# A graph network kernel: residual rows of the fifth sparse layer added by TensorE in the PSUM bank instead of by VectorE, with two shifts in the order of the preparation work

### Which function is being tuned?

```python
def _cheb_layer(h, src, dst, dinv, W, b):
    hn = h * dinv[:, None]
    agg = segment_sum(hn[src], dst, num_segments=N_NODES)
    x1 = -(agg * dinv[:, None])
    return concatenate([h, x1], axis=-1) @ W + b
...
h = tanh(_cheb_layer(x, ..., W1, b1))
for _ in range(3):
    h = tanh(_cheb_layer(h, ..., W2, b2))
L0 = _cheb_layer(h, ..., W3, b3)
...
for i in range(3):
    e = edge_attr @ Wl[i] + bl[i]
    agg = segment_sum(relu(h[src] + e), dst, num_segments=n)
    h = leaky_relu((h + agg) @ W[i] + b[i])          # slope 0.01
...
x = _layernorm(x + L0(x))
x = _layernorm(x + L1(x))
```

### What was edited?

Three things change. (1) In L5 TensorE multiplies the residual rows by the identity into bank `pd` (512 columns, one more matrix product per block, 25 in all), and the four turned blocks are accumulated over them; ScalarE copies the bank to the rows tile, where VectorE added the bank and the residual rows before. The wait for the loaded residual rows moves from VectorE to TensorE. G3, the other phase with such a sum, stays with VectorE. (2) The product and the eviction that sum up the "unsorted" flag are walked two slots later by TensorE and ScalarE; VectorE's comparison stays where it was. (3) The x-row gathers and their stores are laid 4 slots apart instead of 3.5, from slot 210 instead of 230.

```diff
-PREP_COLUMNS, PREP_X = 6, 23
+PREP_COLUMNS, PREP_X = 6, 21
...
-    prep = {(0, 1): ["check"], (1, 0): ["flag"], (1, 6): ["sort"]}
+    prep = {(0, 1): ["check"], (1, 0): ["flag"], (1, 2): ["flag_sum"], (1, 6): ["sort"]}
...
-        prep.setdefault(divmod(10 * PREP_X + 7 * b // 2, 10), []).append(("gather_x", b))
-        prep.setdefault(divmod(10 * PREP_X + 7 * b // 2 + 12, 10), []).append(("store_x", b))
+        prep.setdefault(divmod(10 * PREP_X + 4 * b, 10), []).append(("gather_x", b))
+        prep.setdefault(divmod(10 * PREP_X + 4 * b + 12, 10), []).append(("store_x", b))
...
 # TensorE
-                if what == "flag":
+                if what == "flag_sum":
                     pe.wait_ge(violations_made, 1)
                     pe.matmul(pb[0:1, 0:SR], column_of_ones[:COLS, :], violations[:, :],
                               start=True, stop=True).then_inc(violations_summed, 1)
...
                 pe.wait_ge(row_halves, halves_after(n - 1))
+                if ph == L5:
+                    pe.wait_ge(res_in[q], RES_AT[n])
+                    pe.matmul(pd[:, :], ident[:, :], res[q][:, :], start=True, stop=False)
+                    for j in range(ST):
+                        last = pe.matmul(pd[:, j * D:(j + 1) * D], new[q][:, 0, j * SR:(j + 1) * SR], ident[:, :],
+                                         start=False, stop=j == ST - 1, is_transpose=True)
+                    last.then_inc(back_turned, 2)
+                    return
                 turn_back(pd, new[q][:, 0, :], ST, SR).then_inc(back_turned, 2)
...
 # ScalarE
-                if what == "flag":
+                if what == "flag_sum":
                     act.wait_ge(violations_summed, 1)
...
-                if ph in NORMED:
+                if ph == G3:
+                    return
+                if ph == L5:
+                    for v in range(2):
+                        act.wait_ge(rows_out[v], after_phase(ROWS_OUT_AT, ph - 1, v))
+                    wait(act, normed_out[b % 4], 16 * (b // 4))
+                    act.wait_ge(back_turned, 2 * n + 2)
+                    act.activation(rows_tile(ph, b), pd[:, :].rearrange("p (j f) -> p j f", f=D), ACT.Copy
+                                   ).then_inc(row_halves, 1)
                     return
...
 # VectorE
-                if ph in NORMED:
+                if ph == G3:
...
-                    if ph == L5:
-                        for v in range(2):
-                            dve.wait_ge(rows_out[v], after_phase(ROWS_OUT_AT, ph - 1, v))
-                        wait(dve, normed_out[b % 4], 16 * (b // 4))
-                    else:
-                        dve.wait_ge(y_mm, 2 * PAIRS)
-                        dve.wait_ge(mm_done, 2 * number(L5, 0))
+                    dve.wait_ge(y_mm, 2 * PAIRS)
+                    dve.wait_ge(mm_done, 2 * number(L5, 0))
                     dve.wait_ge(back_turned, 2 * n + 2)
                     dve.wait_ge(res_in[q], RES_AT[n])
                     dve.tensor_tensor(out=rows_tile(ph, b), in0=pd[:, :].rearrange("p (j f) -> p j f", f=D),
                                       in1=res_rows[q], op=ALU.add).then_inc(row_halves, 1)
```

### What did one profiled run look like?

How to read it: one execution, slowest core, us unless ns; L and a number is a source line. 1 busy time by engine, 2 the same in 40 slices (tenths; PEclk the granted TensorE clock), 3 DMA queues, 4 the chain that set the end, 5 groups by cost and what they waited for, 6 DMA issues and landing times. The chain is left out here.

```text
span 3005.2 us, 38382 instructions
## 1 busy us (share of the span) xinstructions
PE 2732.9 (91%) x11730; PEld 1888.9 (63%) x11730; DVE 1980.1 (66%) x5036; ACT 2047.8 (68%) x3525; POOL 1394.7 (46%) x1339
## 2 busy tenths in 40 slices
PE   7789999999998999999999999999888798998773
PEld 5557777777766665667777776777544465554431
DVE  4787787777766743356656665666588565667764
ACT  5457777767765677667767775677466787786765
POOL 0005777772777200044315342444353663757676
PEclk9899999999999999999999999999999899999886
DMA  2233222223454355456655665666676687896442
GB/s 67 78 84 73 61 62 70 54 61 101 141 157 146 108 182 203 169 169 226 221 173 188 214 217 161 195 211 203 204 243 207 187 262 217 262 288 189 144 140 96
DMA packets 462536, 483.55 MB, mean 161 GB/s; under 512 B 45564, under 2 KB 378641, under 8 KB 462330
## 3 DMA queue, kind: packets, MB, share of 16 engines
q1 hardware_dynamic: 414332, 388.95, 41.1%
q0 software_dynamic: 48000, 92.14, 11.0%
HBM read 251.34 MB, written 229.80 MB: 160 GB/s over the span
## 5 line engine op out<-in xcount | busy, mean ns | idle before, releaser
L927 POOL DMA_INDIRECT got<-h_tab,h_idx x400 | 412.2, 1031 | 885.9 <-DMA h_tab<-new_rows 427.0
L1290 ACT ACTIVATE h_t<-mm,b_s 128x512 f32<-128x512 f32 x784 | 494.3, 683 | 320.9 <-PE mm L1061 320.6
L1732 DVE TENSOR_TENSOR low<-h_t,high 128x1024 fp32r<-128x1024 f32 x264 | 321.9, 1220 | 297.0 <-ACT high L1294 296.6
L1061 PE MATMUL mm<-high,w_hi 128*128 128x512 f32 (+1 forms) x1056 | 452.5, 429 | 1.3 <-ACT high L1294 1.3
L1061 PE MATMUL mm<-high,w_lo 128*128 128x512 f32 (+1 forms) x1056 | 415.1, 393 | 0.0
L1061 PE MATMUL mm<-low,w_hi 128*128 128x512 f32 (+1 forms) x1056 | 287.1, 394 | 15.4 <-DVE low L1732 15.3
L1061 PE MATMUL mm<-h_t,w_s 128*128 128x512 f32 (+1 forms) x632 | 291.4, 596 | 0.0
L1294 ACT ACTIVATE high<-h_t 128x1024 fp32r<-128x1024 f32 x264 | 279.6, 1059 | 8.4
L927 POOL DMA_INDIRECT got<-g_tab,g_idx x200 | 216.3, 1081 | 143.8 <-DMA g_tab<-new_rows 69.6
L1761 DVE TENSOR_TENSOR_SCAN agg<-keep,agg,pa 128x512 f32<-128x512 bf16 x125 | 159.7, 1277 | 140.3 <-PE pb L1051 140.2
L1741 DVE SCALAR_TENSOR_TENSOR y_t<-y_t 128x512 f32<-128x512 f32 x252 | 172.9, 686 | 113.2 <-ACT y_t L1307 112.5
(11 more groups left out here) (239 smaller groups left out, 6473.5 us busy)
## 6 DMA issues: line engine op xcount, KB each, us to landing
state_x<-new SPq DMA_DIRECT2D x100, 512.0 KB, 5.0
h_tab<-new_rows SPq DMA_DIRECT2D x100, 512.0 KB, 5.9
state<-state_x SPq DMA_DIRECT2D x100, 512.0 KB
g_tab<-new_rows SPq DMA_DIRECT2D x100, 256.0 KB, 3.9
x_t<-in_x_turned SPq DMA_DIRECT2D x97, 256.0 KB, 4.2
y_in<-y_tab SPq DMA_DIRECT2D x69, 256.0 KB, 4.4
out_x<-y_in SPq DMA_DIRECT2D x69, 256.0 KB, 2.7
y_tab<-z_rows SPq DMA_DIRECT2D x65, 256.0 KB, 2.8
```

The costliest lines, as they stand in the source:

```text
L927: pool.indirect_dma_start(out=to, out_offset=None, in_=table, in_offset=bass.IndirectOffsetOnAxis(ap=index, axis=0)).then_inc(done, 16)
L1061: last = pe.matmul(to[:, 0:cols], w, m, start=begin and i == 0, stop=end and i == len(weights) - 1)
L1290: last = act.activation(h_t[q][:, i, 0:c], mm[q][i][:, 0:c], ACT.Tanh, bias=bias[:, i:i + 1])
L1732: dve.tensor_tensor(out=low[q][:, :, 0:c], in0=h_t[q][:, :, 0:c], in1=high[q][:, :, 0:c].bitcast(f32), op=ALU.subtract).then_inc(h_low, 1)
```

### How long did it take before?

| | before |
|---|---|
| time, median of 3 runs | 3004.16 us (3002.48 to 3008.34) |
| profiled execution, its own time | 3007.28 us |
| span of the profile | 3005.2 us |
| PE (TensorE) busy | 2732.9 us, 91% |
| VectorE (DVE) busy | 1980.1 us, 66% |
| ScalarE (ACT) busy | 2047.8 us, 68% |
| GpSimd (POOL) busy | 1394.7 us, 46% |
| granted TensorE clock, mean | 0.962 |

### What happened to the run time?

About level: a run takes 0.21% less time than it did.

| | before | after |
|---|---|---|
| time, median | 3004.86 us (20 runs, 2999.49 to 3008.53) | 2999.22 us (20 runs, 2987.84 to 3008.84) |
| ratio | | 0.9979, 95% interval 0.9970 to 0.9987 |
| profiled execution, its own time | 3007.28 us | 2994.21 us |
| PE busy | 2732.9 us | 2744.8 us |
| DVE busy | 1980.1 us | 1965.9 us |

The change made the kernel 5.6 us faster by the medians, 0.21% by the ratio. They say where the parts of the change act, not how large the mean gain is.

The account below looks back on a forecast made before the run. In L5 no engine was full, VectorE the tighter in its loop with TensorE; after the flag PE was near its limit. 3004.2 - 3 (L5) - 4 (flag) - 1 (x rows) = 2996 us, 8 times in 10 between 2985 and 3008.

Parts of the forecast that it names:

- the sign: Whole kernel: chances given were faster 0.53, within 0.2% 0.33, slower 0.14.
- its gain for the x rows: x-row stage: the store queue waits 180.3 us but PE lost little; an earlier, wider spread gains about 1 us.
- its L5 term: L5: moving 25 adds off VectorE to TensorE and ScalarE gains an estimated net 3 us.
- the term for the flag: Flag comparison: PE's 4.2 us standstill goes when the sum is walked two slots later; 4 us gained.
- a risk only: Slower case, about 3012 us: x-row stores hold back loads; L5's 11 us products and 5 us waits fall on PE's path.
- four products of 0.43 us each: L5 on TensorE: four products end within 1.88 us, so 25 added products cost 11 us at most.
- TensorE's gaps: L5: part of the added products falls into PE's gaps of 8 us in 50.
- 17 us less work on VectorE would shorten the loop: L5: VectorE loses 25 adds, 17.3 us; its shorter queue gives the loop something, counted within the net 3 us.

### Why the time came out where the prediction put it, although two of its three terms were wrong

**The main cause of the 5.6 us is the wider spacing of the x-row stores, 22 us gained, less the 12 us that the L5 part costs, 6 to 8 of them by late residual rows.** With the x rows moved alone the kernel took 2982.5 us, 22 us below the 3004.4 us of before. With the L5 part alone it took 3016.5 us, 12 us above it. The prediction, 2996 us within 2985 to 3008, had the sum, the sign and the range, and that was luck: its gain for the x rows was 21 us too small and its L5 term 15 us too good, two errors that nearly offset each other. Only the term for the flag came out about as forecast.

**The x rows: the term "PE lost little there, about 1 us gained" was mis-sized; it is 22 us.** The prediction saw that the store queue waited 180.3 us for gathers and held that PE did not feel it. PE felt it twice. The load of y rows that TensorE needs stands behind a store in SyncE's queue, and the store waits for its gather; in the trace of before PE waited 15.5 us in two pieces for those loads, up to 8.5 us each. Around them, in 29 us, it was busy for 15.3 us at a granted clock of 0.63 and 0.66. A pair of node blocks has ten slots and took 28.1 us here ((836.06 - 667.17) / 6 from pair 22 to 28), so stores 3.5 slots apart were asked for every 9.9 us, while in the trace they went out every 11.0 us ((1003.9 - 739.9) / 24). The gathers set that pace: GpSimd issued them back to back and began a new block of them every 11.1 us ((989.0 - 745.7) / 22). The queue fell behind a little with each, until a load came too late. At 4 slots, 11.3 us, it keeps pace: with only the spacing widened the kernel took 2982.3 us and PE had no wait for y rows in that stage. An earlier start added nothing to that: GpSimd's idle 54.7 us with the late start cost no time. Whether the earlier start would have helped at the old spacing was not run.

The total of the queue's waits, from which the prediction started, told little: with both x-row edits it still waited 171.6 us for the gathers, against 180.3 us. What changed is what stood behind it when it waited.

**L5: "about 3 us gained" was wrong in sign; it is 12 us lost.** The prediction took the five microseconds that VectorE waited for residual rows as the price of the same wait on TensorE, and named that as a risk only. TensorE comes to the point earlier than VectorE did: in before, the turn of a block began 2.9 us ahead of VectorE's add (median of 24 blocks, 0.8 to 5.8 us). So its wait is longer: 15.2 us in nine waits with the L5 part alone, 26.4 us in ten when TensorE only waits and VectorE still adds. That second kernel has neither the products nor the evictions and took 3016.6 us, as long as with the whole L5 part. So the wait can cost 12 us by itself. The equal total does not show that it is the same 12 us in both kernels, as TensorE spent the L5 stretch differently:

| L5 stretch, us | length | TensorE busy | not busy |
|---|---|---|---|
| before | 173.8 | 137.2 | 36.6 |
| the wait alone | 182.9 | 137.9 | 45.1 |
| the L5 part alone | 185.2 | 157.3 | 27.9 |
| the L5 part, rows loaded ahead of the state | 173.1 | 151.2 | 21.9 |
| the product alone | 171.8 | 150.8 | 21.0 |

With the wait alone TensorE stood 8.5 us longer. With the L5 part it stood 8.7 us less, as other waits shrank, but worked 20 us more. The late rows are what a further run took away: with two loads of SyncE's queue in the other order TensorE waited 6.1 us for residual rows, and the kernel took 3009.0 us, 6 to 8 us less than with the L5 part as it is in the change. That much of the 12 us is shown to be theirs. The other 4 to 5 us stayed, beside the 6.1 us of waits.

The loads are late by what stands ahead of them in the queue. In eight of the nine waits of the L5 part alone (14.4 of the 15.2 us) the queue had last stood, for 1.8 to 7.7 us, at the store of an earlier block's normed rows, which ScalarE had not scaled yet; then the load of a state was issued, and then the rows. Only at the first block (0.8 us) did the load of the state ahead wait for a product of TensorE. The rows' load went out 1.1 us after that store in the mean of the eight blocks, and landed 5.3 us later; with the two loads swapped these were 0.4 and 4.5 us.

Everything in TensorE's program stands behind such a wait, gin products too. The Trainium skill says, in TensorE: Matmul & The Clock Gate, "The mechanism", that matmuls start and end in strict program order; the trace agrees, no matmul behind a waiting one began before it (the gin product at 2221.01 us came after the turn at 2220.58 us). On VectorE the same lateness was mostly hidden, as it came to the add later for other work: 5.0 us of waits in six of 25 blocks.

**The products were priced at half.** The prediction read four records within 1.88 us as four products of 0.43 us each, 11 us for 25. A float32 product of 512 columns leaves two records. In the changed kernel L5 has 50 for 25 products, and in the L5 part alone the next turn begins 0.86 us after the product (2226.18 to 2227.04 us at full clock). That makes 21.5 us in all, not 11:

```profile
L1212 PE MATMUL pd<-res,ident x50: 592/592/1193, 2142.2 to 2311.1; 128*128 128x512 f32 x50
```

The Trainium skill, FP8 and Floating Point Precision, "TensorE Precision Notes", says that true FP32 takes four passes through the array. The trace agrees in kind: a product of float32r tiles starts 0.23 us after the one before it, and the float32 one takes 0.86 us, 3.7 times as long.

Even so little of the price fell on the path. With the product alone added the kernel was 4.0 us slower (ratio 1.0013, interval 1.0002 to 1.0024), a fifth of 21.5 us: most of it went into TensorE's gaps, as the prediction said. The gaps were not only those for VectorE's sums, whose waits fell by 5.7 us (12.4 us before, 6.7 us then). The waits for ScalarE's scaled rows also fell, from 7.6 to 2.0 us (2100 to 2400 us), and over the whole L5 stretch TensorE stood 15.6 us less. That 17 us less work on VectorE would shorten the loop did not show: VectorE was busy for 43 of 50 us before and 34 to 37 after, and L5 took 173.8 us before, 171.8 us with only the products added and all adds left on VectorE, and 173.1 us with the adds gone and the two loads swapped.

**The flag: 4 us predicted.** PE's 4.2 us wait for the comparison went, and pair 2 began 3.6 us earlier in the traces of the whole change and of the flag alone. At pair 22, ahead of the other two parts, the three traces with the flag moved are 4.0 us ahead of the seven without, in the mean, and do not overlap with them. In the time of the runs the flag alone gave 3 us, with an interval of the ratio (0.9981 to 1.0002) that holds no effect too. So the 4 us are there early in the kernel; how much of them reaches the end is not settled.

**What stays open.** The parts add up to about 2990 us, and the whole change took 2999.2 us in one set of runs and 2996.1 us in another. The two traces of it come from executions at the fast end of its runs and show the parts in full, so where the other 6 to 9 us go is not known. No run had two of the three parts without the third, which would tell which pair does not add up. This leftover also helped the prediction: without it the two errors would have left the time near 2990 us. The 4 to 5 us that are left of the L5 cost with the two loads swapped agree in size with the products' 4 us, but no trace locates either.

### What carries over to other kernels?

A wait is priced by when the engine that takes it over arrives there, not by what the engine that gives it up lost: look up when the awaited transfer is issued and what stands ahead of it in its queue. A queue that waits a lot may cost nothing for long and then 10 us at once, so follow what stands behind the wait, and compare the rate at which the plan asks for the work with the rate at which it is done. When two kernels lose the same time, or a total comes out as forecast, look at the parts before believing that the reason is the same: run each alone, and split a stretch into time busy and time not busy.

### What did the runs show of the hardware?

The granted clock fell during the longer stalls of TensorE, and the first work behind them ran at the lower of its two levels. In before, the waits of 7.0 and 8.5 us ended at 841.24 and 941.52 us; the two stretches behind them at a granted clock of 0.50, which is 1.2 of 2.4 GHz (stretch, length, PE, PEld, DVE, ACT, POOL, clock, DMA share, GB/s):

```profile
841.20:846.70 5.50, 5.46 (x15) 4.48 (x16) 0.00 (x0) 0.60 (x1) 4.28 (x5) 0.50 0.36 99
941.50:945.70 4.20, 4.18 (x8) 2.15 (x9) 0.00 (x0) 0.60 (x1) 3.29 (x4) 0.50 0.36 108
```

Products of float32r tiles started 0.43 us apart at 845.14 us, instead of the usual 0.23 us, and from 946 us on at 0.23 us again. In after, behind a wait of 3.57 us, the clock was 0.50 too (2229.5 to 2231.5 us), and the two records of the identity product took 2.05 us, where they take 1.02 us otherwise:

```profile
2229.49 2.05 PE L1212 MATMUL pd<-res,ident 128*128 128x512 f32 x2 [3.57 <-DMA res<-src_dst_x]
2231.33 1.06 PE L1214 MATMUL pd<-ident,new 128*128 128x128 f32 x4
2232.18 0.89 PE L1051 MATMUL mm<-ident,x_t 128*128 128x128 f32 x4
2232.91 0.60 PE L1051 MATMUL pa<-ident,scaled 128*128 128x128 f32 x4
```

Behind the wait of 2.28 us in the kernel with the L5 part alone the clock stayed at 1.00, and these records took 1.10 us.

This accounts for the x-row stage. The two stalls were 15.5 us of waits. The 9.6 us of work at half the clock behind them would have taken about half of that, 4.8 us, at the full one (an estimate from the rows above). Together these are 20.3 us, and from pair 28 to pair 32 the kernel with the x rows moved alone gained 20.5 us on before.
